# Issue of the small tables behind the whole input, and the tiles' lengths cut from one broadcast row

## The diff under test

GpSimd waits for the eighth tile of `x` before it issues any table. The eight strided DMAs that put each tile's four lengths (and four second lengths) into the rows of their sequences are gone. In their place VectorE takes the columns of each sequence from the rows of all 32 lengths, which were already loaded, with four copies and four additions on 32 rows instead of one of each on 128 rows.

```diff
-    pos_i = wk[:, 2600:2600 + TILES].bitcast(I32)
-    len2_i = wk[:, 2608:2608 + TILES].bitcast(I32)
...
-    TABLES = 16 * (8 + 2 * BPT + 2)
+    TABLES = 16 * (8 + 2)
...
         def _(pool):
             pool.sem_inc(scaled, LEAD)
+            pool.wait_ge(x_in[TILES - 1], 16)
             pool.dma_start(m.ident, t["consts"][:, C_ID:C_ID + P]).then_inc(tables_in, 16)
-            for b in range(BPT):
-                for dst, name in ((pos_i, "lens"), (len2_i, "lens2")):
-                    pool.dma_start(dst[b * S:(b + 1) * S, :],
-                                   bass.AP(t[name].tensor, b, [[0, S], [BPT, TILES]])).then_inc(tables_in, 16)
...
-            nc.vector.tensor_copy(m.lens2_rows, len2_i)
-            link(nc.vector.tensor_scalar(poscol, pos_i, csid, None, ALU.add))
+            for b in range(BPT):
+                rows = slice(b * S, (b + 1) * S)
+                of_tile = lambda row: row[rows, :].rearrange("p (t b) -> p t b", b=BPT)[:, :, b]
+                nc.vector.tensor_copy(m.lens2_rows[rows, :], of_tile(len2b_i))
+                link(nc.vector.tensor_scalar(poscol[rows, :], of_tile(lens_i), csid[rows, :], None, ALU.add))
```

## What the kernel has to compute

```python
def _L0_cond_ref(x, Wq, Wk, Wv, Wo, q_norm_w, k_norm_w, k_cache, v_cache, block_table, cache_seqlens):
    ...
    q = jnp.einsum('bsd,ed->bse', x, Wq).reshape(bsz, seqlen, HQ, D)
    k = jnp.einsum('bsd,ed->bse', x, Wk).reshape(bsz, seqlen, HK, D)
    v = jnp.einsum('bsd,ed->bse', x, Wv).reshape(bsz, seqlen, HK, D)
    q = _rmsnorm(q, q_norm_w)
    k = _rmsnorm(k, k_norm_w)
    pos = cache_seqlens[:, None] + jnp.arange(seqlen)[None, :]
    q = _rope(q, pos)
    k = _rope(k, pos)
    ...
```

## Baseline

| what | before |
|---|---|
| time, median of 3 runs | 1491.91 us |
| the profiled execution's own time, and its span | 1496.84 us, 1495.1 us |
| TensorE busy over the span | 1374.7 us (92%) |
| VectorE / ScalarE / GpSimd busy | 955.5 / 839.3 / 726.8 us |
| mean granted TensorE clock | 0.978 |
| DMA, mean over the span | 153 GB/s |
| first matmul | 8.40 us |
| last of the small tables issued | 11.09 us |
| cache pages of the first sequence issued, first half | from 47.78 us |

### Profiler output for the unedited kernel

The page is one execution under the profiler, slowest core; times in us unless marked ns, Lnnn a source line. Parts: engine busy times, 40 slices in busy tenths (PEclk is TensorE's granted clock), DMA queues, the critical chain, the costliest instruction groups (busy, mean ns, idle before and its releaser), DMA issues. The chain is left out here.

```text
span 1495.1 us, 31259 instructions
## 1 busy us (share of the span) xinstructions
PE 1374.7 (92%) x8272; PEld 1119.6 (75%) x8272; DVE 955.5 (64%) x2588; ACT 839.3 (56%) x2145; POOL 726.8 (49%) x938
## 2 busy tenths in 40 slices
PE   5999999989899999999999999998989988889698
PEld 4878888868778778778777877877878865565496
DVE  2587878856666666666666766666970037888427
ACT  3488989865555555555555555555322226566412
POOL 2086777773555455455555545454766631211012
PEclk9999999989999999999999999999999999999899
DMA  8553343456877777787787777773111140000351
GB/s 192 139 146 116 116 137 105 128 153 184 251 215 221 237 217 225 227 247 223 217 245 221 226 221 243 225 218 100 57 36 50 49 190 3 0 0 0 113 163 57
DMA packets 246202, 228.41 MB, mean 153 GB/s; under 512 B 28976, under 2 KB 209360, under 8 KB 244368
## 3 DMA queue, kind: packets, MB, share of 16 engines
q1 hardware_dynamic: 216080, 134.70, 31.1%
q0 software_dynamic: 30080, 93.21, 20.5%
HBM read 200.45 MB, written 27.34 MB: 152 GB/s over the span
## 5 line engine op out<-in xcount | busy, mean ns | idle before, releaser
L856 DVE CUSTOM_DVE_ANT_0 wk<-psum,wk 128x544 f32<-128x544 f32 x256 | 185.6, 725 | 218.9 <-PE psum L768 201.0
L245 POOL DMA_INDIRECT gathered_values<-in_v,idx_now x256 | 260.0, 1016 | 109.5 <-issue 58.3
L887 ACT ACTIVATE wk<-psum 128x512 f32<-128x512 f32 x256 | 152.9, 597 | 270.3 <-PE psum L774 270.3
L788 PE MATMUL psum<-wk,gathered_values 128*128 128x128 f32 x2048 | 271.6, 276 | 1.7 <-ACT wk L887 1.3
L788 PEld LDWEIGHTS psum<-wk,gathered_values 128*128 128x128 f32 x2048 | 249.7, 192 | 2.4 <-ACT wk L887 1.7
L417 POOL TENSOR_SCALAR roped<-raw,wk 128x128 f32<-128x128 f32 x320 | 181.9, 585 | 124.2 <-DVE raw L591 122.6
L767 PE MATMUL psum<-gathered_keys,qb 128*128 128x288 f32 x512 | 171.6, 417 | 48.0 <-DMA gathered_keys<-in_kT 45.3
L881 ACT ACTIVATE wk<-wk,small 128x544 f32<-128x544 f32 x256 | 191.7, 749 | 31.3 <-DVE small L860 9.0
L623 PE MATMUL psum<-w_high,x_high 128*128 128x512 f32 x384 | 158.6, 413 | 16.7 <-DVE w_low L538 10.2
L774 PE MATMUL psum<-ident,wk 128*128 128x128 f32 x1024 | 155.5, 275 | 0.3
L768 PE MATMUL psum<-gathered_keys,qb 128*128 128x256 f32 x512 | 153.8, 382 | 0.0
(11 more groups left out here) (255 smaller groups left out, 2568.6 us busy)
## 6 DMA issues: line engine op xcount, KB each, us to landing
gathered_keys<-in_kT SPq DMA_DIRECT2D x1024, 64.0 KB
q_dram<-stage_q SPq DMA_DIRECT2D x64, 256.0 KB, 2.3
qb<-q_dram POOLq DMA_DIRECT2D x32, 512.0 KB
gathered_values<-in_w SPq DMA_DIRECT2D x11, 1024.0 KB, 5.3
wo_raw<-in_wo SPq DMA_DIRECT2D x32, 256.0 KB, 2.7
big<-lag_dram SPq DMA_DIRECT2D x32, 256.0 KB, 5.4
v_dram<-stage_v SPq DMA_DIRECT2D x64, 64.0 KB, 1.9
k_dram<-stage_q SPq DMA_DIRECT2D x16, 256.0 KB, 2.3
```

The lines of the kernel that those rows point to most:

```text
L245: pool.indirect_dma_start(out=value_block(m, half, k), out_offset=None, in_=t["v"].rearrange("a g k n -> (a g k) n"), in_offset=bass.Indir ...
L788: ins = nc.tensor.matmul(out_bank(j // HALF)[:, r * P:(r + 1) * P], value_block(m, slot, k)[:, r * D:(r + 1) * D], probs_t[:, j % 2, k * P ...
L856: nc.vector.tensor_tensor_reduce(out=masked[:, j % 2, :], in0=scores_bank(j), in1=mask[:, j // HK, :], scale=1.0, scalar=-3.0e38, op0=ALU. ...
L887: nc.scalar.activation(probs_t[:, j % 2, :], turned_bank(), ACT.Copy).then_inc(p_copied, 1)
```

## Timing with the edit

Change in run time: -0.47%.

The changed kernel took 1487.24 us (median of 22 runs, 1483.74 to 1493.88); the kernel before, run beside it, took 1494.11 us (22 runs, 1488.45 to 1500.84). The ratio is 0.9953 with a 95% interval of 0.994 to 0.9966, so 7.0 us saved, between 5.1 and 9.0. The profiled execution took 1486.86 us with a span of 1485.1 us, against 1496.84 and 1495.1 before.

What follows compares the result with a forecast made beforehand. The kernel was taken as bound first by its input's arrival, then by TensorE. Gains of 6.5, 1.5 and 1 us made 9 us; less 1 us of waiting, 8 us: 1484 us, range 1480 to 1489.

Steps and rivals of the forecast that it cites:

- The wait of 6.5 us for tile 1 goes: TensorE before unit 1: tile 1 lands before unit 0 is done, so the 6.51 us of idle time goes.
- The weight pieces of unit 0 come 1.5 us closer together, and unit 1 runs 1 us nearer the later pace: Start of the kernel: unit 0's pieces about 1.5 us closer; unit 1 about 1 us nearer 0.22 us a matmul.
- 1 us of waiting for the later tables: TensorE at the second chunk: tables in at 26 to 31 us, split at 33 to 38, wanted at 35.
- The gain lasts, as TensorE is full afterwards: After the front: the 9 us gained lasts, because TensorE is then full.
- The sum of 8 us: Whole kernel: 9 us gained at the front, against 1 us of waiting for tables, giving 1484 us.
- The other side: Input limited by SyncE's own queue; split ends near 48 us, TensorE stalls 4 us: 1496 us; chance of slower 0.03.

## Afterwards

### Why the prediction was right

The prediction said 1484 us, 8 us under the 1491.91 known then. Measured were 1487.24 us beside 1494.11, a saving of 7.0 us (5.1 to 9.0), and, in a second comparison of the same kernels, 0.9935 (0.9909 to 0.996), or 9.7 us (6.0 to 13.6).

The main cause is what was named: eight loads of 1 KB took every fourth 4-byte number and kept the DMA engines busy, so that the input came late. With these eight loads put back in front, all tables in front as well, and VectorE's new form kept, the kernel took 1494.91 us, and tile 1 (the second 128 rows of the input) reached ScalarE at 19.12 us. With the same eight loads reading neighbouring numbers, the same count and bytes in the same place, tile 1 came at 10.34 us and the time was 1489.33 us, ratio to before 0.9949 (0.9921 to 0.9978). A packet of these loads took 763 ns in the one case and 42 ns in the other.

Step by step (a unit is the work of twelve matmuls, one chunk of the weights on one tile):

- **The wait of 6.5 us for tile 1 goes: right.** TensorE now starts unit 1 at 12.54 us instead of 22.50. From the last matmul of unit 0 to the first of unit 1 it was 7.10 us, and is 0.26.
- **The weight pieces of unit 0 come 1.5 us closer together, and unit 1 runs 1 us nearer the later pace: right in kind, too small.** From the first to the last matmul start of unit 0 it was 7.00 us and is 4.83, so 2.2 us. Unit 1 took 4.49 us, with most of its first matmuls starting 0.43 us apart, and now takes 2.73, so 1.8 us. The first matmul also comes 0.95 us earlier (7.45 instead of 8.40), which had not been counted. Together the four terms are 11.7 us where 9 was written.
- **1 us of waiting for the later tables: right in kind, a little small.** The tables reached VectorE at 26.47 us (predicted 26 to 31), VectorE's split of the second chunk ended at 32.78 (33 to 38), and TensorE would have wanted it at 31.59 (35; before, it had reached that unit at 43.34, not 44): 1.24 us from there to 32.83. The start of unit 8 is 10.51 us ahead of before and that of unit 9 10.37; that of unit 7 had been 11.75 ahead.
- **The gain lasts, as TensorE is full afterwards: right in the traces.** GpSimd's first norm is 10.3 us ahead, the first scores of the cached attention 10.2, and the profiled span 10.0, where the measured saving is 7.0 us (5.1 to 9.0). The profiled execution of the kernel before took 1496.84 us, 2.7 over its median, and that of the changed kernel 1486.86, 0.4 under its own; these two make up the difference between 10.0 and 7. The front of before may itself be a late one, too. With the strided loads in front again the first norm came at 71.6 us, not 73.4, and from there to the two traces of the changed kernel (63.1 and 63.7) it is 8.5 and 7.9 us. Behind the front, the cached attention lasted from 703.0 to 713.8 us with the same instructions. Whether it also gives part of the gain back steadily isn't settled.
- **The sum of 8 us: near the measured 7.0 partly by luck.** In these traces the terms of the front are 2.7 us larger than written and the waiting only 0.2 us larger, so that the front is 10.5 us ahead; the time saved was less than that.
- **The other side** (the last tile of the input, tile 7, stays near 28 us, the tables come too late, 1496 us) did not occur with this change: tile 7 had landed at 14.3 us. That late tables stall TensorE is real, though. With the eight strided loads behind the input, TensorE waited 11.51 us at unit 8 and the kernel took 1499.38 us.

What the prediction left joined was the share of the change's two halves. Dropping the strided loads is all of the gain that shows. Putting the other ten tables behind the input brings nothing that shows and costs 0.7 to 1.0 us at the front (first norm at 63.1 and 63.7 us with the wait, 62.1 and 63.0 without), because the tables then reach VectorE later than its last split of the input. In the total time this isn't measurable (1485.97 us with the wait, 1487.84 without).

### What to carry to other kernels

A small load isn't cheap because it is small: look at the busy share of the DMA engines beside the GB/s in the stretch. Here the engines were 73% busy at 123 GB/s in the first 22 us, and behind that stood loads with a step in the innermost dimension of the source. Load the row whole and take the columns on an engine that has time (here 1.0 us of VectorE in place of some 9 us of late input). Cure the costly load before changing the order: with the same loads behind the input, the stores and the tables came late, and all of the gain was lost (1499.38 us).

### What the runs showed of the hardware

- **Slow loads of one queue hold up the issue on another.** SyncE took 16.65 us to issue seven tiles of the input in the kernel before, and 3.38 us in the kernel after. With the strided loads put back in front it took 16.56 us, and with the same loads of neighbouring numbers 4.80. The strided loads stood on GpSimd's queue, not on SyncE's. A long issue row can thus be an effect of another queue's loads and not of a busy SyncE. The row of the kernel before:

```profile
3.68 16.65 SPq L347 DMA_DIRECT2D gathered_keys<-in_xT  x7
```

- **The price is in the step, not in the bytes.** 128 packets of 64 bytes took 763 ns each with a step of four numbers, and 42 ns with neighbouring numbers.
- **The matmul spacing shows a clock level that the granted column doesn't.** In both kernels the first matmuls, after an idle TensorE, start 0.43 us apart, and the granted clock of that stretch is recorded as 1.00; from 12.5 us on in the kernel after they are 0.23 apart. In the kernel before they are 0.43 apart again after its long idle time, there with a granted clock of 0.52 (22.50 to 26.20 us). With the strided loads put back in front they are as far apart after an idle time of 5.0 us, from 20.5 to 24.1 us, and the column says 1.00. The Trainium skill, TensorE: Matmul & The Clock Gate, "Wait — 56ns, not 53.3ns?", gives 426.7 and 215.7 ns between starts of back-to-back matmuls of 512 columns at 1.2 and 2.4 GHz. By that the first matmuls ran at 1.2 GHz; the trace agrees with the first figure (0.43 us), and its later spacing of 0.227 us is 5% above the second. The windows view of the kernel after (the first matmuls) and of the kernel before (after the idle time):

```profile
7.40:12.20 4.80, 4.75 (x11) 3.80 (x12) 3.51 (x6) 3.15 (x5) 0.00 (x0) 1.00 1.04 369
```
```profile
22.50:26.20 3.70, 3.70 (x9) 2.94 (x10) 0.69 (x1) 0.63 (x1) 0.00 (x0) 0.52 1.02 339
```

- **One stage carries the spread of the whole kernel.** The cached attention, with the same instructions, lasted from 703.0 to 713.8 us. Of the 10.8 us between the shortest and the longest, 6.4 are busy time of TensorE (652.95 and 659.39 us). What sets it in each execution was not isolated.
